# Attention scores: the causal mask moved from VectorE to TensorE, signals to ScalarE per bank, one key block's sum moved from GpSimd to TensorE

## Chip, cores and metric

The kernel runs on one core of a Trainium2 chip. The metric is the time of one execution on the device, in microseconds. Everything is computed in one launch.

## What is computed

One transformer block with modulation (adaLN), batch 4, 1024 tokens, width 1024. The attention in it has 32 query heads in groups of four to 8 key heads, head size 32, rotary positions and a causal mask:

```python
q = q * cos + _rotate_half(q) * sin
k = k * cos + _rotate_half(k) * sin
qg = q.reshape(B, N_KV_HEADS, GROUP, T, D_HEAD)
att = jnp.einsum('bhgqd,bhkd->bhgqk', qg, k) / math.sqrt(D_HEAD)
causal = jnp.tril(jnp.ones((T, T), dtype=bool))
att = jnp.where(causal[None, None, None], att, -jnp.inf)
probs = jax.nn.softmax(att, axis=-1)
ctx = jnp.einsum('bhgqk,bhkd->bhgqd', probs, v)
...
h = _layernorm(x, axis=-1) * (1 + ca) + sa
x = x + ga * _L0_attn_ref(h, Wq, Wk, Wv, Wo)
h = _layernorm(x, axis=-1) * (1 + cb) + sb
x = x + gb * _L0_ffn_ref(h, lora_A, lora_B, W, bias, lora_weights)
```

## The kernel before

It has three parts in time: projections of q, k and v (`qkv`, to about 625 us), attention (`attention`, to about 1740 us) and the output and feed-forward products (`linear_half`). The change touches attention, and a few lines of `qkv` that prepare constants for it.

Attention has 32 steps, one for each pair of batch entry and key head (`NG` = 32). A step n holds the four query heads of one key head. Two kinds of scores are computed:

- Maxima (`max_product`, L248 to L253; `max_reduce`, L263). Scores with queries on the partitions, for the row maxima alone. Their causal mask is added by TensorE: a matmul of the identity `identr` against a table `maskS`, both bf16, into the same PSUM bank (L248 where the unit is 128 keys wide, else L253). VectorE reduces each bank. At the end of a step's maxima they are turned by TensorE (L1156), copied by ScalarE and stored as two more rows of the stacked queries, so that the maximum is subtracted within the other product. The maxima of step n+1 run beside the exponentials of step n.
- Scores for the exponentials (`scores`, L1112), transposed: keys on the partitions, queries in columns. The queries are taken in two halves of 512. In half 0 there are key blocks 0 to 3, in half 1 key blocks 0 to 7; of a block on the diagonal only the columns from the diagonal on are computed, so widths are 512, 384, 256 and 128. A unit (`EXP_UNITS`, 20 a step) is two heads where the width is over 256, else four; it fills two banks of `scores` (one where the width is 128). There are two such pairs of banks (`SS` = 2), so scores of unit u wait, bank by bank, for the exponentials of unit u-2 (`s_ex`).

Twelve of the 20 units touch the diagonal (`DIAGONAL`). For these VectorE adds a mask in PSUM to the first 128 columns of every head (`mask_diagonal`, L1020) and signals `s_dm`. ScalarE (`exp`, L962 for the 128-wide unit, else L966 in two halves) waits for `s_dm` on those units and for `s_p2` on the others, which TensorE raises once per unit.

The probabilities of key block 0 go to `acc` (`p_sum`), all others to a ring of 12 places (`ring`, `p_ring`). TensorE multiplies them with v (`values`, L1133). The sums over keys are formed so: GpSimd adds the ring places to `acc` (`add`, L1072), 15 additions a step; then TensorE multiplies `acc` with ones (`sums`, L1165), and adds the last block of half 1 (`TAIL`, key block 7) straight from the ring (L1170). In the last step there is no GpSimd part, and TensorE sums every block (`last_sums`, L1148). A ring place is free when its values are done and it was added, or, for blocks of `TAIL`, when the sums are done.

The order on every engine is one list, `STEPS`, written by `group_steps`: unit after unit, with the maxima spread between them, values two units behind the scores, the sums of half 1 at unit 9 of the next step, those of half 0 at unit 16, the turn at unit 17. Each engine walks the same list and takes its part. DMA issues are SyncE's.

Of the kernel before, what the change touches and what calls it, by code (L numbers as in the profile page):

```python
# [14 lines left out]
P = 128  # L15
# [40 lines left out]
ND = len(DIAGONAL)  # L56
RING_UNITS = [u for u in range(NE) if EXP_UNITS[u][1] > 0]
NR = len(RING_UNITS)
TAIL_FROM = {0: 4, 1: 7}
# [129 lines left out]
class Shared:  # L189


    def __init__(self, nc, ctx):
        def sb(name, shape, dt=F32):
            return ctx.enter_context(nc.sbuf_tensor(name, shape, dt))
# [3 lines left out]
        self.maskS = sb("mask_q_k", [P, 2, G, P], BF16)[:, 0, :, :]  # L198
# [83 lines left out]
def qkv(nc, block, early, sh, consts, x_in, wq_in, wk_in, wv_in, c_in, wmod_in, silu_cols, mod_cols, rope_in, qk_out, v_out):  # L282
# [3 lines left out]
    with ExitStack() as ctx:  # L286
# [127 lines left out]
        def _(act):  # L414
# [60 lines left out]
            for m in range(HB):  # L475
                if m == HB - 1:
                    act.wait_ge(s_hl.sem, s_hl.at(DC * HB))
                    nc.scalar.activation(sh.identr, ident, ACT.Copy).then_inc(sh.init.sem, 1)
                    for i in range(G):
                        nc.scalar.activation(sh.maskS[:, i, :], consts[:, P:2 * P], ACT.Copy).then_inc(sh.init.sem, 1)  # L480
# [22 lines left out]
        def _(dve):  # L503
# [72 lines left out]
            for m in range(HB):  # L576
                if m == HB - 1:
                    dve.wait_ge(s_hl.sem, s_hl.at(DC * HB))
                    nc.vector.memset(sh.mhl.bitcast(F32), 0.0).then_inc(sh.init.sem, 1)
                    nc.vector.memset(sh.negm[:, 1, :, 0:WIDE[0]], LARGE).then_inc(sh.init.sem, 1)  # L580
                    dve.wait_ge(sh.init.sem, sh.init.at(G + 5))
# [62 lines left out]
        def _(pe):  # L644
# [29 lines left out]
            def first_max(i):  # L674
                if i == 0:
                    pe.wait_ge(sh.init.sem, sh.init.at(G + 5))
# [64 lines left out]
def attention(nc, block, sh, consts, qk_in, v_in, wmod_in, silu_cols, mod_cols, modv, pre, cs, wo_in, la_in, lb_in, lw_in, s_pre, ctx_out, sums_out, inv_t):  # L741


    with ExitStack() as ctx:
# [22 lines left out]
        def count(name, step=1):  # L767
            return Count(nc, ctx, name, step)
# [4 lines left out]
        s_p2, s_ex, s_pv, s_dm = count("exp_scores"), count("probs_ready", 2), count("values_done"), count("diagonal_masked")  # L773
# [163 lines left out]
        def _(act):  # L937

            def exp(n, u):
                hf, j, hs, lo, w = EXP_UNITS[u]  # L940
                if u in DIAGONAL:
                    act.wait_ge(s_dm.sem, s_dm.at(ND * n + DIAGONAL.index(u) + 1))
                else:
                    act.wait_ge(s_p2.sem, s_p2.at(NE * n + u + 1))
# [16 lines left out]
                if w == P:  # L961
                    nc.scalar.activation(p, src, ACT.Exp, scale=SM_SCALE).then_inc(s_ex.sem, 2)  # L962
                else:
                    per = len(hs) // 2
                    for a in range(2):
                        nc.scalar.activation(p[:, a * per:(a + 1) * per, :], src[:, a * per:(a + 1) * per, :], ACT.Exp,  # L966
                                             scale=SM_SCALE).then_inc(s_ex.sem, 1)
# [45 lines left out]
        def _(dve):  # L1013
# [3 lines left out]
            def mask_diagonal(n, u):  # L1017
                at, heads = scores_of(n, u)[:, :, 0:P], len(EXP_UNITS[u][2])
                dve.wait_ge(s_p2.sem, s_p2.at(NE * n + u + 1))
                nc.vector.tensor_tensor(at, at, consts[:, 2 * P:3 * P].rearrange("p (a n) -> p a n", a=1).broadcast_to([P, heads, P]),  # L1020
                                        ALU.add).then_inc(s_dm.sem, 1)

# [19 lines left out]
            for step in STEPS:  # L1042
                kind, n = step[0], step[1]
                if kind == "scores" and step[2] in DIAGONAL:
                    mask_diagonal(n, step[2])
                elif kind == "mod":
# [47 lines left out]
        def _(pe):  # L1094
# [3 lines left out]
            def scores(n, u):  # L1098
# [9 lines left out]
                for a in range(len(hs) // per):  # L1108
                    h0 = hs[0] + a * per
                    if at >= SS:  # L1110
                        pe.wait_ge(s_ex.sem, s_ex.at(at - SS) + a + 1)
                    last = nc.tensor.matmul(o[a], ks[n % QS][0:KS, j * P:(j + 1) * P],  # L1112
                                            qs[n % QS][0:KS, h0:h0 + per, lo:lo + w], start=True, stop=True)
                last.then_inc(s_p2.sem, 1)
# [542 lines left out]
```

## Time and profile before

| | |
|---|---|
| median of 3 runs | 2504.25 us (2503.09 to 2514.14) |
| span of the profiled execution | 2510.1 us |
| granted TensorE clock, mean | 0.990 |
| TensorE matmul, busy | 2433.2 us, 13716 instructions |
| VectorE, busy | 1698.5 us |
| GpSimd, busy | 1650.9 us |
| ScalarE, busy | 1046.8 us |

The profile is of one execution. Times are in us from the start of the span, unless marked ns. PE is TensorE's matmul and PEld its weight load, which runs beside the matmuls; DVE is VectorE, ACT ScalarE, POOL GpSimd. The start of a matmul is recorded, its end is modelled, so a busy PE row alone doesn't tell that it works at its pace: differences between starts do. Lines are those of the kernel before. An fp32 product with 32 columns of weights appears as two instructions for each head.

### The profile page before, as it was taken

What the parts mean: (1) busy time and instruction counts of PE and PEld (TensorE: products, weight loads), DVE (VectorE), ACT (ScalarE), POOL (GpSimd) and SP (SyncE); (2) the same over time, 40 slices, a digit from 0 to 9 for tenths busy, and PEclk for the clock granted to TensorE, in tenths of its full rate; (3) what the DMA queues carried; (4) which work ended last, traced back from release to release, by engine and by line L of the source; (5) the groups of instructions that cost most, each with busy time, mean ns of one, the idle gap of its engine ahead of it and who ended that gap; (6) DMA issues with size and microseconds to landing.
All of it is one profiled execution on the core that took longest, in us unless ns stands there. A gap on an engine that the chain in (4) does not pass through costs nothing. (4 is left out here: it accounts for less than half of the span.)

```text
span 2510.1 us, 36950 instructions
## 1 busy us (share of the span) xinstructions
PE 2433.2 (97%) x13716; PEld 1678.6 (67%) x13716; DVE 1698.5 (68%) x2878; ACT 1046.8 (42%) x1873; POOL 1650.9 (66%) x865
## 2 busy tenths in 40 slices
PE   5999999999999999999999999998999999999998
PEld 3788888887555555555555555554688788888886
DVE  4766666677888887888878888873655354455553
ACT  3433333331666666666666666665211111111111
POOL 3743333341798998999989999993755455555543
PEclk9999999999999999999999999999999999999999
DMA  6532333351535325344233334312433333333330
GB/s 229 201 118 85 115 113 116 122 155 72 161 99 145 73 66 160 82 114 108 66 89 82 82 94 137 82 48 93 134 97 96 100 94 101 110 93 100 110 93 25
DMA packets 179727, 267.49 MB, mean 107 GB/s; under 512 B 20508, under 2 KB 113884, under 8 KB 178400
## 3 DMA queue, kind: packets, MB, share of 16 engines
q1 hardware_dynamic: 179552, 265.13, 36.0%
q8 instruction: 113, 1.85, 0.3%
q14 instruction: 62, 0.51, 0.1%
HBM read 183.22 MB, written 80.81 MB: 105 GB/s over the span
## 5 line engine op out<-in xcount | busy, mean ns | idle before, releaser
L1072 POOL TENSOR_TENSOR p_sum<-p_sum,p_ring 128x1024 f32<-128x1024 f32 (+2 forms) x465 | 991.4, 2159 | 81.0 <-PE ctx_ps L1133 59.7
L263 DVE TENSOR_REDUCE neg_max<-scores_q 128x1 f32<-128x512 f32 (+1 forms) x1168 | 708.7, 655 | 124.0 <-PE scores_q L250 66.0
L966 ACT ACTIVATE p_ring<-scores 128x512 f32<-128x512 f32 (+1 forms) x896 | 453.0, 565 | 243.1 <-DVE scores L1020 178.6
L250 PE MATMUL scores_q<-k_stack,q_stack 96*128 96x512 f32 (+1 forms) x1473 | 442.6, 380 | 3.0 <-DVE neg_max L263 2.0
L1112 PE MATMUL scores<-q_stack,k_stack 98*128 98x512 f32 (+1 forms) x1216 | 423.6, 425 | 12.3 <-ACT p_ring L966 8.8
L617 POOL TENSOR_TENSOR roped_hilo<-roped_hilo 128x512 fp32r<-128x512 f32 x80 | 105.8, 1322 | 339.7 <-ACT roped_hilo L459 339.7
L1112 PEld LDWEIGHTS scores<-q_stack,k_stack 98*128 98x128 f32 x1216 | 198.4, 192 | 175.4 <-ACT p_ring L966 93.2
L250 PEld LDWEIGHTS scores_q<-k_stack,q_stack 96*128 96x128 f32 x1473 | 266.2, 192 | 71.2 <-DVE neg_max L263 36.3
L666 PE MATMUL proj_ps<-h_hi,w_hi 128*128 128x512 f32 x752 | 300.3, 399 | 0.7 <-POOL w_lo L606 0.7
L666 PE MATMUL proj_ps<-h_hi,w_lo 128*128 128x512 f32 x752 | 294.3, 391 | 0.0
L666 PE MATMUL proj_ps<-h_lo,w_hi 128*128 128x512 f32 x752 | 293.6, 390 | 0.0
L1504 POOL TENSOR_TENSOR h_scaled<-h_scaled,mod_now 128x512 f32<-128x512 f32 x64 | 65.4, 1043 | 329.8 <-DVE h_scaled L1449 329.7
L1020 DVE TENSOR_TENSOR scores<-scores,consts 128x256 f32<-128x256 f32 (+1 forms) x384 | 197.4, 515 | 92.0 <-PE scores L1112 91.5
L1133 PE MATMUL ctx_ps<-p_ring,v 128*32 128x512 f32 (+3 forms) x2560 | 232.4, 470 | 0.0
L1576 PE MATMUL pf<-we_hi,h_hi 128*128 128x512 f32 x512 | 200.2, 391 | 6.5 <-POOL h_lo L1508 6.5
L1576 PE MATMUL pf<-we_hi,h_lo 128*128 128x512 f32 x512 | 200.0, 391 | 0.0
L1576 PE MATMUL pf<-we_lo,h_hi 128*128 128x512 f32 x512 | 199.9, 390 | 0.0
L1529 PE MATMUL po<-wo_hi,ctx_hi 128*128 128x512 f32 x496 | 197.2, 398 | 1.9 <-issue 1.9
L1529 PE MATMUL po<-wo_hi,ctx_lo 128*128 128x512 f32 x496 | 194.2, 392 | 0.0
L1529 PE MATMUL po<-wo_lo,ctx_hi 128*128 128x512 f32 x496 | 194.2, 391 | 0.0
L447 ACT COPY proj_raw<-proj_ps 128x512 f32<-128x512 f32 x96 | 56.3, 587 | 325.0 <-PE proj_ps L666 324.5
L1401 DVE TENSOR_TENSOR gated<-po,ga 128x512 f32<-128x512 f32 x64 | 44.2, 691 | 199.3 <-PE po L1529 178.3
(178 smaller groups left out, 3709.9 us busy)
## 6 DMA issues: line engine op xcount, KB each, us to landing
q_stack<-qk_t SPq DMA_DIRECT2D x96, 512.0 KB, 6.9
qk_t<-roped_hilo SPq DMA_DIRECT2D x80, 512.0 KB, 2.8
x_in<-in_L_attn_resid SPq DMA_DIRECT2D x32, 512.0 KB, 6.3
ctx_t<-ctx_raw SPq DMA_DIRECT2D x64, 256.0 KB, 5.6
prefetched<-in_L_wmod SPq DMA_DIRECT2D x4, 4096.0 KB, 13.3
prefetched<-ctx_t SPq DMA_DIRECT2D x31, 512.0 KB, 4.1
prefetched<-inv_t SPq DMA_DIRECT2D x124, 128.0 KB, 5.5
k_stack<-qk_t SPq DMA_DIRECT2D x96, 128.0 KB, 8.8
```

The lines of the kernel that those rows point to most:

```text
L250: last = nc.tensor.matmul(dst[:, a, :], qs[0:MHI, h, i * P:(i + 1) * P], ks[0:MHI, lo:lo + w], start=not first and (a == 0 or not diag), s ...
L263: nc.vector.tensor_reduce(sh.negm[:, lo // HALF, hs[0]:hs[-1] + 1, i:i + 1], src, AX.X, ALU.max, negate=True).then_inc(sh.s_mx.sem, 1)
L617: nc.gpsimd.tensor_tensor(lo, lo.bitcast(F32), qst[r % QST][:, 0, :].bitcast(F32), ALU.subtract).then_inc(s_rl.sem, 1)
L666: last = nc.tensor.matmul(pps[e % PPS][:, :], w[a][c][:, k, :], h[m % 2][i][:, k, :], start=(k == 0 and n == 0), stop=(k == DC - 1 and n = ...
L966: nc.scalar.activation(p[:, a * per:(a + 1) * per, :], src[:, a * per:(a + 1) * per, :], ACT.Exp, scale=SM_SCALE).then_inc(s_ex.sem, 1)
L1020: nc.vector.tensor_tensor(at, at, consts[:, 2 * P:3 * P].rearrange("p (a n) -> p a n", a=1).broadcast_to([P, heads, P]), ALU.add).then_inc ...
L1072: nc.gpsimd.tensor_tensor(a, a, probs(n, u), ALU.add).then_inc(s_ap.sem, 1)
L1112: last = nc.tensor.matmul(o[a], ks[n % QS][0:KS, j * P:(j + 1) * P], qs[n % QS][0:KS, h0:h0 + per, lo:lo + w], start=True, stop=True)
L1133: last = nc.tensor.matmul(cps[DH * h:DH * (h + 1), lo - hf * HALF:HALF], V[:, b % 2, j, g * DH:(g + 1) * DH], p[:, a, :], start=(j == 0), ...
L1504: nc.gpsimd.tensor_tensor(v, v, cur[:, 4 * h:4 * h + 4, 1:2].broadcast_to([P, 4, P]), ALU.add).then_inc(s_hf.sem, 1)
L1529: last = nc.tensor.matmul(po[h][:, :], cs[slot][a][:, k, :], wo[w][:, k, h * HALF:(h + 1) * HALF], start=(k == 0 and n == 0), stop=(k == D ...
L1576: mm = nc.tensor.matmul(pf[h][:, :], hs[a][:, k, :], we[w][:, k, h * HALF:(h + 1) * HALF], start=(k == 0 and n == 0), stop=(k == DC - 1 an ...
```

## The change

- The table `maskT` is kept beside `maskS`; both are written during the projections, each by one ScalarE instruction that repeats a 128x128 block four times (before: four instructions for `maskS`). The counts that others wait for change from 9 to 7.
- In `scores`, each bank of a diagonal unit gets a second matmul, `identr` against `maskT`, into the first 128 columns of every head: 128 columns where a bank holds one head, 256 with two, 512 with four. VectorE's `mask_diagonal` and the semaphore `s_dm` go.
- TensorE raises `s_p2` after each bank, twice a unit (by 2 at once for the 128-wide unit), and ScalarE's second half waits for the second.
- `TAIL_FROM` of half 1 is 6 and not 7: GpSimd no longer adds key block 6 of half 1 (14 additions a step), and `sums` takes it straight from the ring.

```diff
--- before.py
+++ after.py
@@ -53,10 +53,9 @@
             EXP_UNITS.append((_hf, _j, _hs, _lo, _n))
 NE = len(EXP_UNITS)
 DIAGONAL = [u for u in range(NE) if EXP_UNITS[u][3] == P * EXP_UNITS[u][1]]
-ND = len(DIAGONAL)
 RING_UNITS = [u for u in range(NE) if EXP_UNITS[u][1] > 0]
 NR = len(RING_UNITS)
-TAIL_FROM = {0: 4, 1: 7}
+TAIL_FROM = {0: 4, 1: 6}
 QUADS = [[u for u in range(NE) if EXP_UNITS[u][:2] == k] for k in sorted(set(e[:2] for e in EXP_UNITS))]
 NQ = len(QUADS)
 QUAD_OF = {u: q for q in range(NQ) for u in QUADS[q]}
@@ -195,7 +194,8 @@
 
         q0, self.V, q1 = sb("q_stack0", [P, G, T], F32R), sb("v", [P, 2, TT, KV * DH]), sb("q_stack1", [P, G, T], F32R)
         self.qs, self.ks = [q0, q1], [sb(f"k_stack{i}", [P, T], F32R) for i in range(2)]
-        self.maskS = sb("mask_q_k", [P, 2, G, P], BF16)[:, 0, :, :]
+        masks = sb("masks", [P, 2, G, P], BF16)
+        self.maskS, self.maskT = masks[:, 0, :, :], masks[:, 1, :, :]
         self.identr = sb("ident_b", [P, 2, P], BF16)[:, 0, :]
         self.mhl = sb("neg_max_hilo", [P, P], F32R)[:, :]
         self.mrow = sb("neg_max_rows", [2 * G * TT, P], F32R)[:, :]
@@ -476,8 +476,9 @@
                 if m == HB - 1:
                     act.wait_ge(s_hl.sem, s_hl.at(DC * HB))
                     nc.scalar.activation(sh.identr, ident, ACT.Copy).then_inc(sh.init.sem, 1)
-                    for i in range(G):
-                        nc.scalar.activation(sh.maskS[:, i, :], consts[:, P:2 * P], ACT.Copy).then_inc(sh.init.sem, 1)
+                    for i, table in enumerate((sh.maskS, sh.maskT)):
+                        one = consts[:, (i + 1) * P:(i + 2) * P].rearrange("p (a n) -> p a n", a=1)
+                        nc.scalar.activation(table, one.broadcast_to([P, G, P]), ACT.Copy).then_inc(sh.init.sem, 1)
                 for c in range(NC):
                     take(m, c)
                     if c in TURN_V:
@@ -578,7 +579,7 @@
                     dve.wait_ge(s_hl.sem, s_hl.at(DC * HB))
                     nc.vector.memset(sh.mhl.bitcast(F32), 0.0).then_inc(sh.init.sem, 1)
                     nc.vector.memset(sh.negm[:, 1, :, 0:WIDE[0]], LARGE).then_inc(sh.init.sem, 1)
-                    dve.wait_ge(sh.init.sem, sh.init.at(G + 5))
+                    dve.wait_ge(sh.init.sem, sh.init.at(7))
                 for c in range(NC):
                     if m + 1 < HB:
                         for k in TURN_H.get(c, ()):
@@ -673,7 +674,7 @@
 
             def first_max(i):
                 if i == 0:
-                    pe.wait_ge(sh.init.sem, sh.init.at(G + 5))
+                    pe.wait_ge(sh.init.sem, sh.init.at(7))
                 n, m = FIRST_MAXIMA[i]
                 if m == 0:
                     pe.wait_ge(sh.s_st[n].sem, sh.s_st[n].at(1))
@@ -770,7 +771,7 @@
         s_one, s_k2 = count("ones_ready"), count("k_stack2_ready")
         s_st, s_v, s_mr = sh.s_st, sh.s_v, sh.s_mr
         s_mx, s_ml, s_mt, s_me = sh.s_mx, sh.s_ml, sh.s_mt, sh.s_me
-        s_p2, s_ex, s_pv, s_dm = count("exp_scores"), count("probs_ready", 2), count("values_done"), count("diagonal_masked")
+        s_p2, s_ex, s_pv = count("exp_scores", 2), count("probs_ready", 2), count("values_done")
         s_ap = count("probs_added_pool")
         s_sm, s_st2, s_ce = count("sums_ready"), count("sums_taken"), count("ctx_taken")
         s_co, s_so = ([count(f"{n}{i}", 16) for i in range(2)] for n in ("ctx_stored", "sums_stored"))
@@ -938,10 +939,7 @@
 
             def exp(n, u):
                 hf, j, hs, lo, w = EXP_UNITS[u]
-                if u in DIAGONAL:
-                    act.wait_ge(s_dm.sem, s_dm.at(ND * n + DIAGONAL.index(u) + 1))
-                else:
-                    act.wait_ge(s_p2.sem, s_p2.at(NE * n + u + 1))
+                act.wait_ge(s_p2.sem, s_p2.at(NE * n + u) + (2 if w == P else 1))
                 if j == 0:
                     if n >= 2:
                         act.wait_ge(s_sm.sem, s_sm.at(2 * (n - 2) + hf + 1))
@@ -963,6 +961,8 @@
                 else:
                     per = len(hs) // 2
                     for a in range(2):
+                        if a:
+                            act.wait_ge(s_p2.sem, s_p2.at(NE * n + u + 1))
                         nc.scalar.activation(p[:, a * per:(a + 1) * per, :], src[:, a * per:(a + 1) * per, :], ACT.Exp,
                                              scale=SM_SCALE).then_inc(s_ex.sem, 1)
 
@@ -1013,12 +1013,6 @@
         def _(dve):
             dve.wait_ge(sh.s_pj.sem, sh.s_pj.at(NC * HB))
             nc.vector.memset(ones[:, :], 1.0).then_inc(s_one.sem, 1)
-
-            def mask_diagonal(n, u):
-                at, heads = scores_of(n, u)[:, :, 0:P], len(EXP_UNITS[u][2])
-                dve.wait_ge(s_p2.sem, s_p2.at(NE * n + u + 1))
-                nc.vector.tensor_tensor(at, at, consts[:, 2 * P:3 * P].rearrange("p (a n) -> p a n", a=1).broadcast_to([P, heads, P]),
-                                        ALU.add).then_inc(s_dm.sem, 1)
 
             def mod_rows(i):
                 part, ps = PARTS[i][0], mp[BANK[("mod", i)]]
@@ -1041,9 +1035,7 @@
 
             for step in STEPS:
                 kind, n = step[0], step[1]
-                if kind == "scores" and step[2] in DIAGONAL:
-                    mask_diagonal(n, step[2])
-                elif kind == "mod":
+                if kind == "mod":
                     mod_rows(n)
                 elif kind == "max":
                     max_reduce(nc, dve, sh, mp[BANK[step]], n, step[2])
@@ -1109,9 +1101,12 @@
                     h0 = hs[0] + a * per
                     if at >= SS:
                         pe.wait_ge(s_ex.sem, s_ex.at(at - SS) + a + 1)
+                    diag = u in DIAGONAL
                     last = nc.tensor.matmul(o[a], ks[n % QS][0:KS, j * P:(j + 1) * P],
-                                            qs[n % QS][0:KS, h0:h0 + per, lo:lo + w], start=True, stop=True)
-                last.then_inc(s_p2.sem, 1)
+                                            qs[n % QS][0:KS, h0:h0 + per, lo:lo + w], start=True, stop=not diag)
+                    if diag:
+                        last = nc.tensor.matmul(o[a][:, :, 0:P], identr, sh.maskT[:, 0:per, :], start=False, stop=True)
+                    last.then_inc(s_p2.sem, 2 if w == P else 1)
 
             def max_scores(n, m):
                 if m == 0:
```

## Rows read from the trace of the kernel before

**Rows 1.** The page, busy time of each engine (share of the span) xinstructions.

```profile
PE 2433.2 (97%) x13716; PEld 1678.6 (67%) x13716; DVE 1698.5 (68%) x2878; ACT 1046.8 (42%) x1873; POOL 1650.9 (66%) x865
```

**Rows 2.** Windows: length, PE, PEld, DVE, ACT, POOL busy (instructions), PEclk, DMA share, GB/s.

```profile
760.00:1640.00 880.00, 869.54 (x6080) 470.47 (x6076) 722.07 (x1390) 561.00 (x1095) 817.23 (x384) 1.00 0.39 101
```

**Rows 3.** Timeline: start, length, engine, line, op, out<-in: two turns of maxima.

```profile
1146.05 0.28 PE L1156 MATMUL scores_q<-consts,neg_max_hilo 128*128 128x128 f32 x1
...
1179.95 0.28 PE L1156 MATMUL scores_q<-consts,neg_max_hilo 128*128 128x128 f32 x1
```

**Rows 4.** Waits, 760 to 1640 us: total us, times, longest us.

```profile
ACT p_ring L966 <- DVE scores L1020: 148.0, 179, 4.9
...
POOL p_sum L1072 <- PE ctx_ps L1133: 44.3, 25, 2.8
...
PE scores L1112 <- ACT p_ring L966: 5.3, 22, 0.3
```

**Rows 5.** Groups by line: count, busy us, mean ns, idle before (second: 760 to 1640).

```profile
L1020 DVE TENSOR_TENSOR scores<-scores,consts 128x256 f32<-128x256 f32 (+1 forms) x384 | 197.4, 515 | 92.0 <-PE scores L1112 91.5
...
L1072 POOL TENSOR_TENSOR p_sum<-p_sum,p_ring 128x1024 f32<-128x1024 f32 x255 | 600.0, 2377 | 48.4 <-PE ctx_ps L1133 39.7 <-POOL p_sum L1072 8.1 <-ACT p_ring L966 0.7
```

**Rows 6.** Timeline of TensorE around the pause at 1156 us.

```profile
1155.09 0.63 PE L250 MATMUL scores_q<-k_stack,q_stack 96*128 96x512 f32 x2
...
1156.02 0.40 PE L250 MATMUL scores_q<-k_stack,q_stack 96*128 96x512 f32 x1
1156.66 0.50 PE L1112 MATMUL scores<-q_stack,k_stack 98*128 98x512 f32 x1 [0.24 <-ACT p_ring L966]
...
1157.67 0.28 PE L253 MATMUL scores_q<-mask_q_k,ident_b 128*128 128x256 bf16 x1
```

**Rows 7.** Timeline of ScalarE and VectorE before that pause.

```profile
1156.12 0.87 ACT L966 ACTIVATE p_ring<-scores 128x384 f32<-128x384 f32 x2 [0.66 <-DVE scores L1020]
...
1155.66 0.42 DVE L1020 TENSOR_TENSOR scores<-scores,consts 128x256 f32<-128x256 f32 x1
```

**Rows 8.** Timeline at the turn: weight load with its wait, products.

```profile
1146.63 0.19 PEld L250 LDWEIGHTS scores_q<-k_stack,q_stack 96*128 96x128 f32 x1 [0.27 <-DVE neg_max L263]
...
1146.63 0.45 PE L250 MATMUL scores_q<-k_stack,q_stack 96*128 96x384 f32 x1
...
1148.16 0.50 PE L250 MATMUL scores_q<-k_stack,q_stack 96*128 96x512 f32 x1
```

**Rows 9.** Timeline at 1172 us: two masks, one product between; its weight loads.

```profile
1172.02 0.23 PE L253 MATMUL scores_q<-mask_q_k,ident_b 128*128 128x128 bf16 x1
...
1172.39 0.23 PE L253 MATMUL scores_q<-mask_q_k,ident_b 128*128 128x128 bf16 x1
...
1172.02 0.10 PEld L253 LDWEIGHTS scores_q<-mask_q_k,ident_b 128*128 128x128 bf16 x1 [0.26 <-issue]
1172.02 0.20 PEld L250 LDWEIGHTS scores_q<-k_stack,q_stack 96*128 96x128 f32 x1
```

**Rows 10.** Timeline of TensorE: masks of 256 and 128 columns beside 384-column products.

```profile
1143.58 0.28 PE L253 MATMUL scores_q<-mask_q_k,ident_b 128*128 128x256 bf16 x1
...
1143.88 0.23 PE L253 MATMUL scores_q<-mask_q_k,ident_b 128*128 128x128 bf16 x1
...
1145.49 0.34 PE L250 MATMUL scores_q<-k_stack,q_stack 96*128 96x384 f32 x1
1145.67 0.23 PE L253 MATMUL scores_q<-mask_q_k,ident_b 128*128 128x128 bf16 x1
...
1145.98 0.23 PE L253 MATMUL scores_q<-mask_q_k,ident_b 128*128 128x128 bf16 x1
```

**Rows 11.** Timeline of TensorE: values of two key blocks, sums of one.

```profile
1152.58 0.86 PE L1133 MATMUL ctx_ps<-p_ring,v 128*32 128x256 f32 x16
...
1165.79 0.43 PE L1170 MATMUL scores_q<-p_ring,ones_v 128*32 128x128 f32 x8
```

**Rows 12.** Timeline of TensorE: the sums that wait for GpSimd in the last step.

```profile
1709.22 1.93 PE L1165 MATMUL scores_q<-p_sum,ones_v 128*32 128x512 f32 x8 [2.82 <-POOL p_sum L1072]
```

## The prediction

> **What bounds the kernel now.** I read the page first: TensorE's matmul row is busy 97% of the span, GpSimd's 66%, VectorE's 68% [rows 1]. The ends of matmuls are modelled, so this is a suspicion and no proof. Second, the stretch of whole steps of attention, 760 to 1640 us: TensorE 869.5 of 880 us at a granted clock of 1.00, GpSimd 817.2, VectorE 722.1, ScalarE 561.0 [rows 2]. Two engines could set the pace, TensorE or GpSimd. Third, the period. The turn of the maxima (L1156) runs once a step, at 1146.05 and again at 1179.95, 33.90 us later, so 26 steps lie in the stretch [rows 3]. Fourth, who waits for whom in it. TensorE's longest pause in sum is for ScalarE's exponentials, 5.3 us in 22 places. ScalarE waits 148.0 us for VectorE's mask addition, and GpSimd 44.3 us for TensorE's values [rows 4]. So ScalarE is late because of the masks, but TensorE hardly is, and GpSimd waits for TensorE, not the other way about. I conclude that a step costs what TensorE's instructions cost and about 1 us of pauses (below). A change that gives TensorE work in order to free VectorE pays for it here.
>
> **Masks leave VectorE.** 384 additions, twelve a step, 515 ns each [rows 5]: 6.2 us of VectorE's time a step. VectorE isn't the bound, so this is worth only the pauses that it causes on TensorE. I found two.
>
> The first is at 1156. VectorE adds the mask of the second 384-wide unit at 1155.66, ScalarE starts at 1156.12 after 0.66 us of idling for it [rows 7], and TensorE's scores come at 1156.66. The four matmuls before 1156.02 ran 0.23 us apart, so they were due at 1156.25: 0.41 us. Behind them the row at 1156.66, two of 512 and two of 256 columns, takes 1.01 us until the mask at 1157.67, where that pace makes 0.71: 0.30 us more, since the weights weren't loaded ahead [rows 6]. Together 0.71 us, in 22 of 26 steps [rows 4]. With the mask on TensorE, ScalarE can start when its own previous exponentials end, 0.66 us sooner, more than the 0.41. I take the pause as gone: 31 x 22/26 x 0.71 = 18.6 us.
>
> The second is at the turn. A maximum waits 0.27 us for its bank, which VectorE, busy with mask additions, frees late. From 1146.63 to 1148.16 TensorE does a 384 product, two pairs of mask and 512 product, a 512 product and the start of a mask [rows 8]; by the pace of other rows 0.18 + 2 x 0.37 + 0.23 + 0.04 = 1.19 us, against 1.53. The 0.34 us goes too, I take it, with VectorE's 6.2 us: 31 x 0.34 = 10.5 us. The bounds of both together are 0 and 29 us.
>
> **Masks arrive on TensorE.** Per step 22 matmuls of the bf16 identity against the mask: in each half, the 512-wide and the 384-wide units give 4 + 4 of 128 columns, the 256-wide unit 2 of 256, the 128-wide unit 1 of 512. That is 4096 columns. The kernel does this for the maxima already, so the price can be read where a mask stands in the same sequence as no mask:
> - with a 512 product: mask at 1172.02, next mask at 1172.39, so 0.37 us for the two [rows 9], less 0.235 for the product alone [rows 6]: 0.135. The weight rows tell why: the identity takes 0.10 us to load, the weights of the product behind it 0.20, and a 128-column mask is too short to cover them [rows 9].
> - with a 384 product: 1145.67 to 1145.98 is 0.31, less 0.18 for the product alone (1145.49 to 1145.67): 0.13 [rows 10].
> - a mask of 256 with a 384 product: 1143.58 to 1143.88, 0.30, less 0.18: 0.12 [rows 10].
> - a mask of 512: between the 0.135 of a short mask and the 0.23 of a 512 product. It does cover the load behind it, so it is nearer to the product; I take 0.20.
>
> A step: 8 x 0.135 + 8 x 0.13 + 4 x 0.12 + 2 x 0.20 = 3.0 us. Thirty-one full steps: 93 us. In the last step, which has no maxima, TensorE is less dense and ScalarE the slower of the two; I add 1 us for it (bounds 0 and 3).
>
> The Trainium skill ("TensorE: Matmul & The Clock Gate", section "Back-to-back issue gap") gives about 56 ns for an isolated 128-column matmul and about 81 ns in a stream of weight loads and matmuls. By its 81 ns, with 109 and 216 ns for 256 and 512 columns, a step of masks would be an estimated 2.2 us and 31 steps 67 us. No pair read here shows that price.
>
> **Signals bank by bank.** TensorE now counts after each bank, and ScalarE waits once more between its halves. Queued behind that wait on ScalarE are its own next exponentials and copies; TensorE's scores two units on wait for those. Since the first bank is reported earlier than today and the second no later, no one is late by it. ScalarE has 561 of 880 us to do [rows 2]: 0.
>
> **Key block 6 into the sums.** GpSimd loses one addition of 128x1024 a step, 2377 ns [rows 5]. It waits for TensorE already [rows 4], so this is worth nothing in the steady part. At the end TensorE waits 2.82 us for GpSimd before the sums at 1709.22 [rows 12]. One addition less, and a slower TensorE ahead of it, end that: -2.8 us. TensorE gets four fp32 products of 256 columns, in eight instructions, a step. Sixteen instructions for a 256 and a 128 block are a row of 0.86 us, the eight of a 128 block one of 0.43 [rows 11]; the difference is 0.43, and 31 x 0.43 = 13.3 us. The ring place of this block is now held until the sums of the half (unit 9 of the next step); its next user is unit 14 of that step, so no wait comes in. The last step sums every block on TensorE today and is unchanged. The two constant tables, made by two ScalarE instructions in place of four during the projections, lie beside TensorE's products: 0.
>
> **The sum.** 93 + 1 + 13.3 - 18.6 - 10.5 - 2.8 = +75 us. The profiled execution's span is 2510.1 us, 5.9 above the median of 2504.25 and inside the three runs; the difference goes onto the median: 2579 us, +3.0%.
>
> **The rivals.**
> 1. The masks cost their columns only: 4096 columns at 2.4 GHz, the level of a granted clock of 1.00, is 1.71 us a step, 54.6 us for 32. Then 54.6 + 13.3 - 18.6 - 10.5 - 2.8 = +36, 2540 us. For it: a mask's own weights load fast. Against: 0.135 in place of 0.053 in the pairs read. The skill's page named above comes near this case with its 56 ns. Chance 0.16.
> 2. Not slower: TensorE's busy row is only its modelled ends, and the chain VectorE, ScalarE, bank paces the step. VectorE would then give back its 6.2 us, masks and sums would fill TensorE's hidden waits, and the next bound is GpSimd: 817.2 us in 26 steps, less 2.4, is 29.1 us, with its 1.7 us of waiting for TensorE 30.8. From 33.9 this is -3.1 us a step, -96 us: 2408 us. Hidden waits of over 3.4 us a step (3.0 + 0.43) turn the sign. Against: at 1172 VectorE does no mask, and yet the pairs cost the same as at 1145. Chance 0.05.
> 3. The masks cost more: each exposes the whole weight load behind it, 0.20 us [rows 9], because in the scores that load also carries the wait for ScalarE. 22 x 0.20 = 4.4 us a step, 136 us; 136 + 1 + 13 - 32 = +118, 2622 us. Against: in the pairs read that load stands behind the mask too. Chance 0.08.
> 4. It doesn't do what it says: ScalarE still waits, for TensorE in VectorE's place, and neither pause goes. 75 + 29 = +104, 2608 us. Chance 0.12.
>
> The forecast, with the terms as taken, has 0.59 and by itself 2563 to 2598. The range for 8 in 10 reaches to rivals 1 and 4: 2540 to 2611. About 0.5% is what a measurement of this kernel can tell from no change. Faster by over that: 0.04, within: 0.02, slower: 0.94.
>
> **What would show it.** The turns (L1156) 36.3 us apart instead of 33.9. A mask of 128 in the scores with its 512 product within 0.37 us. TensorE's pauses for ScalarE near 0, ScalarE idle for TensorE and no longer for VectorE. VectorE near 530 us of 880, GpSimd near 700. The pause of 2.8 us ahead of the last sums gone. If the masks' places were 0.06 us, or the period stayed under 34.5, the prediction would be wrong in its main term; if the period is right and a pause at the second 384-wide unit still stands, the credit was.

## The result and the profile after

The changed kernel takes 2561.88 us (median of 4 runs, 2560.55 to 2563.33) against 2504.11: ratio 1.0223, 95% interval 1.0208 to 1.0239. The forecast was 2579 us, with 2540 to 2611 as its range: slower as forecast, 17 us less than forecast.

The page after, busy time of each engine and the group of the new masks (columns as in [rows 1] and [rows 5]; in the changed kernel scores are L1105, their masks L1108, the turn L1151, the GpSimd additions L1064):

```profile
PE 2506.1 (98%) x14567; PEld 1716.1 (67%) x14668; DVE 1560.1 (61%) x2494; ACT 1041.6 (41%) x1871; POOL 1577.3 (62%) x834
...
L1108 PE MATMUL scores<-masks,ident_b 128*128 128x128 bf16 (+2 forms) x667 | 166.4, 250 | 0.0
```

VectorE has 138 us less to do and GpSimd 74 us less, and the kernel is slower. A stretch as long as that of [rows 2] shows why (windows, same columns): TensorE pauses 1.7 us in 880 and not 10.5.

```profile
770.00:1650.00 880.00, 878.29 (x6378) 473.12 (x6451) 573.67 (x1018) 523.00 (x1027) 708.36 (x337) 1.00 0.37 94
```

The waits of that stretch. ScalarE no longer waits for VectorE (148.0 us in [rows 4]) but for TensorE's masks; GpSimd's wait for TensorE has grown from 44.3 to 163.5 us; of TensorE's own pauses one row of 1.1 us is left.

```profile
POOL p_sum L1064 <- PE ctx_ps L1128: 163.5, 48, 7.4
ACT p_ring L966 <- PE scores L1108: 104.6, 96, 4.1
...
PE scores_q L250 <- DVE neg_max L263: 1.1, 3, 0.4
```

The period, from the timeline of TensorE at two turns as in [rows 3]: 36.11 us in place of 33.90.

```profile
1177.08 0.28 PE L1151 MATMUL scores_q<-consts,neg_max_hilo 128*128 128x128 f32 x1
...
1213.19 0.28 PE L1151 MATMUL scores_q<-consts,neg_max_hilo 128*128 128x128 f32 x1
```

All 31 turns, before and after (the line's own view: lengths min, median, max, then first and last start). From first to last it is 1032.7 us before and 1098.4 after: +65.7 us in 30 steps, 2.19 each. A few steps are longer than the others; an ordinary one, the median of the 30, takes 36.12 us in place of 33.90, and "turns apart" below is this median.

```profile
L1156 PE MATMUL scores_q<-consts,neg_max_hilo x31: 272/280/280, 659.9 to 1692.6; 128*128 128x128 f32 x31
L1151 PE MATMUL scores_q<-consts,neg_max_hilo x31: 279/279/279, 659.3 to 1757.7; 128*128 128x128 f32 x31
```

That is more than the 49.3 us between the two spans. The rest was given back elsewhere: 0.6 us before the first turn, 6.3 us from the last turn to the last product of attention (44.0 us before, 37.7 after, differences of starts), and 9.6 us after attention (773.6 and 764.0 us, from that product to the end of the span), in a part that the change doesn't touch. The last of these is taken up in the experiments, the one before it in the section on the prediction.

### The profile page after: what moved, and what is told of

It reads as the page before. It is cut to its first block and busy times, and to the rows that moved or that the text cites. A ratio compares the mean times of both kernels' runs of the same rounds, so it can differ in the third digit from the quotient of the medians.

```text
span 2559.4 us, 38305 instructions
## 1 busy us (share of the span) xinstructions
PE 2506.1 (98%) x14567; PEld 1716.1 (67%) x14668; DVE 1560.1 (61%) x2494; ACT 1041.6 (41%) x1871; POOL 1577.3 (62%) x834
## 5 line engine op out<-in xcount | busy, mean ns | idle before, releaser
L1064 POOL TENSOR_TENSOR p_sum<-p_sum,p_ring 128x768 f32<-128x768 f32 (+1 forms) x434 | 917.1, 2143 | 219.6 <-PE ctx_ps L1128 209.1
L263 DVE TENSOR_REDUCE neg_max<-scores_q 128x1 f32<-128x512 f32 (+1 forms) x1168 | 708.5, 658 | 380.3 <-PE scores_q L253 272.5
L1105 PE MATMUL scores<-q_stack,k_stack 98*128 98x512 f32 (+1 forms) x1216 | 461.6, 445 | 3.1 <-ACT p_sum L966 1.2
L250 PE MATMUL scores_q<-k_stack,q_stack 96*128 96x512 f32 (+1 forms) x1473 | 457.9, 396 | 2.3 <-DVE neg_max L263 2.3
L1105 PEld LDWEIGHTS scores<-q_stack,k_stack 98*128 98x128 f32 x1216 | 222.4, 195 | 149.2 <-issue 134.1
L966 ACT ACTIVATE p_sum<-scores 128x512 f32<-128x512 f32 x256 | 138.2, 595 | 140.2 <-PE scores L1108 74.1
L1108 PE MATMUL scores<-masks,ident_b 128*128 128x128 bf16 (+2 forms) x667 | 166.4, 250 | 0.0
```

The source lines that it names most:

```text
L250: last = nc.tensor.matmul(dst[:, a, :], qs[0:MHI, h, i * P:(i + 1) * P], ks[0:MHI, lo:lo + w], start=not first and (a == 0 or not diag), s ...
L263: nc.vector.tensor_reduce(sh.negm[:, lo // HALF, hs[0]:hs[-1] + 1, i:i + 1], src, AX.X, ALU.max, negate=True).then_inc(sh.s_mx.sem, 1)
L1064: nc.gpsimd.tensor_tensor(a, a, probs(n, u), ALU.add).then_inc(s_ap.sem, 1)
L1108: last = nc.tensor.matmul(o[a][:, :, 0:P], identr, sh.maskT[:, 0:per, :], start=False, stop=True)
```

## The experiments

They were run in three groups, each beside the kernel before, whose median in them was 2508.9 (13 runs), 2508.6 (23) and 2507.4 us (28); ratios are to that. Beside the changed kernel it was 2504.11 in four runs, so a total here can lie 3 to 5 us above what the result lets expect.

### The two parts alone

`masks_only` is the changed kernel with this edit:

```diff
-TAIL_FROM = {0: 4, 1: 6}
+TAIL_FROM = {0: 4, 1: 7}
```

> The changed kernel with key block 6 of the second half back on GpSimd (15 additions a step); masks and signals stay as changed. If the two parts add up and TensorE paces the step, it is 0.44 us a step faster than the changed kernel, 31 steps: 2548 us, with turns 35.7 us apart. If GpSimd's relief was worth something, because GpSimd and not TensorE is what the step waits for, it is no faster than 2562 or slower.

Measured: 2553.93 us, ratio 1.0175 (1.0149 to 1.0201). Its turns are 35.69 us apart, as expected; the total is 6 us above the 2548 expected, about as much as the kernel before lies higher in this group.

`block6_only` is the kernel before with the opposite edit.

> The kernel before with key block 6 of the second half summed by TensorE straight from the ring; VectorE still adds the masks. TensorE theory: turns 34.3 us apart instead of 33.9, +13.6 us, less up to 2.8 us of waiting for GpSimd at the end: 2515 to 2518 us. Rival, a shared bound with GpSimd: 2504 or less.

Measured: 2520.27 us, ratio 1.0040 (1.0027 to 1.0053), 2 us above the expected range. Turns 34.32 us apart.

The parts add up: 0.43 us a step for key block 6 with masks on TensorE (36.12 - 35.69), 0.42 without (34.32 - 33.90). GpSimd's 2.4 us less a step bought nothing in a step. Its price can be seen in the timeline of the changed kernel, where the row of sums from the ring holds 16 instructions and 0.86 us, against 8 and 0.43 in [rows 11]:

```profile
1196.78 1.07 PE L1160 MATMUL scores_q<-p_sum,ones_v 128*32 128x512 f32 x8
1197.64 0.86 PE L1165 MATMUL scores_q<-p_ring,ones_v 128*32 128x256 f32 x16
```

### What the masks cost while VectorE had them

`no_mask` is the kernel before with no mask on the transposed scores:

```diff
-                if u in DIAGONAL:
-                    act.wait_ge(s_dm.sem, s_dm.at(ND * n + DIAGONAL.index(u) + 1))
-                else:
-                    act.wait_ge(s_p2.sem, s_p2.at(NE * n + u + 1))
+                act.wait_ge(s_p2.sem, s_p2.at(NE * n + u + 1))
...
-                if kind == "scores" and step[2] in DIAGONAL:
-                    mask_diagonal(n, step[2])
-                elif kind == "mod":
+                if kind == "mod":
```

> The kernel before with no mask at all on the transposed scores (VectorE's additions are left out, ScalarE waits for TensorE at once, and the exponent is scaled by 0.05 so that unmasked scores stay finite). It measures what VectorE's masks cost today. My reading of the two traces: 1.0 us a step of pauses and 3 to 6 us in the last step, so 2465 to 2470 us, turns 32.9 us apart. If the pauses were the 0.94 us of the prediction: 2472. If a mask on TensorE costs its columns only (1.71 us a step), this kernel must lie at 2562 - 13.6 - 54.6 = 2494.

Measured: 2491.64 us, ratio 0.9923 (0.9896 to 0.9951), turns 33.23 us apart. This was a miss: I had expected 2465 to 2470. All that VectorE's masks cost is 0.67 us an ordinary step (0.53 by the mean of the 30), some 17 us in the run, and not 0.94 or 1.0. The diff leaves out two lines in which ScalarE's exponent is scaled by 0.05. The pause at the second 384-wide unit of [rows 6] is gone, but of the waits at the turn [rows 8] half is left without any mask. The same sequence as there, from a 384 product to a 512 product, in `no_mask`:

```profile
1142.09 0.37 PE L250 MATMUL scores_q<-k_stack,q_stack 96*128 96x384 f32 x1
...
1143.46 0.47 PE L250 MATMUL scores_q<-k_stack,q_stack 96*128 96x512 f32 x1
```

It takes 1.37 us: 1.53 with VectorE's masks, 1.19 by the pace of other rows. So 0.18 us of that wait was there without any mask.

The expectation also gave a total, 2494 us, at which a mask on TensorE would cost its columns only, and 2491.64 is near it. The total can't decide this: between the two profiles the changed kernel takes 3.3 us less before the first turn, 5.6 less from the last turn to the end of attention and 5.5 less after it, and 81.7 us more in the 30 steps. The steps decide.

From here to the changed kernel it is 36.12 - 33.23 = 2.89 us an ordinary step, some 0.43 of it key block 6, so 22 masks cost 2.45 us net (2.3 by the means of the 30). That is neither 1.71 (their columns) nor 3.0 (their places). The two timelines side by side show where the difference is. Most units of two masks cost 0.25 us. The 128-wide unit of the first half, however, costs nothing. In `no_mask`, from its scores (L1107) to the next mask of the maxima:

```profile
1151.52 0.39 PE L1107 MATMUL scores<-q_stack,k_stack 98*128 98x512 f32 x1
1151.75 0.88 PE L250 MATMUL scores_q<-k_stack,q_stack 96*128 96x512 f32 x3
1152.47 0.28 PE L253 MATMUL scores_q<-mask_q_k,ident_b 128*128 128x256 bf16 x1
```

and in the changed kernel, with a mask of 512 columns in between:

```profile
1188.58 0.40 PE L1105 MATMUL scores<-q_stack,k_stack 98*128 98x512 f32 x1
1188.82 0.39 PE L1108 MATMUL scores<-masks,ident_b 128*128 128x512 bf16 x1
1188.86 0.82 PE L250 MATMUL scores_q<-k_stack,q_stack 96*128 96x512 f32 x3
1189.53 0.28 PE L253 MATMUL scores_q<-masks,ident_b 128*128 128x256 bf16 x1
```

Both take 0.95 us. The three products of `no_mask`, one of 512 and two of 256 columns, take 0.72 us until the mask behind them, where the pace of [rows 6] and [rows 8] makes 0.47, in a row that calls TensorE busy all the time; the mask fell into that. What it waits for stands in the row of the weight loads: a bank of the maxima, which VectorE frees with its reduction (L263). VectorE does no mask here, so this hole is the reductions' own.

```profile
1152.13 0.30 PEld L250 LDWEIGHTS scores_q<-k_stack,q_stack 96*128 96x128 f32 x2 [0.41 <-DVE neg_max L263]
```

At the turn some more goes the same way. From the turn to the mask of the maxima ahead of the next values it is 2.27 us in `no_mask` (1141.51 to 1143.78) and 2.57 in the changed kernel (1177.08 to 1179.65): two masks of 256 columns and one of 512 cost 0.30 us together, where two of 256 alone cost 0.25 elsewhere.

### Columns or weight load

`wide_masks` makes 16 of the 22 masks twice as wide, the new half zeros (the lines that make the wider table aren't shown):

```diff
-                    if diag:
+                    if diag and per == 1:
+                        last = nc.tensor.matmul(o[a][:, :, 0:2 * P], identr, sh.maskW[:, :, :], start=False, stop=True)
+                    elif diag:
                         last = nc.tensor.matmul(o[a][:, :, 0:P], identr, sh.maskT[:, 0:per, :], start=False, stop=True)
```

> The changed kernel with every mask of 128 columns widened to 256 by 128 columns of zeros (16 of the 22 masks of a step); the result is the same. If the place of a mask is set by the weight load behind it, the columns cost nothing: 2562 us within 5, turns 36.1 us apart. If its columns set it, 16 x 53 ns x 32 = 27 us more: 2589 us, turns 37.0 us apart.

Measured: 2562.94 us, ratio 1.0214 (1.0186 to 1.0242), turns 36.11 us apart. The 2048 added columns a step cost nothing that can be seen. In its timeline a mask of 256 columns with its 512 product takes 0.36 us, where one of 128 takes 0.37 in [rows 9]:

```profile
1186.11 0.28 PE L1111 MATMUL scores<-mask_wide,ident_b 128*128 128x256 bf16 x1
1186.15 0.48 PE L1108 MATMUL scores<-q_stack,k_stack 98*128 98x512 f32 x1
1186.47 0.28 PE L1111 MATMUL scores<-mask_wide,ident_b 128*128 128x256 bf16 x1
```

`masks_paired` asks the same question from the other side. It is the changed kernel with both products of a unit first and both masks after them:

```diff
-                    if diag:
-                        last = nc.tensor.matmul(o[a][:, :, 0:P], identr, sh.maskT[:, 0:per, :], start=False, stop=True)
-                    last.then_inc(s_p2.sem, 2 if w == P else 1)
+                    if not diag:
+                        last.then_inc(s_p2.sem, 2 if w == P else 1)
+                if diag:
+                    for a in range(len(hs) // per):
+                        nc.tensor.matmul(o[a][:, :, 0:P], identr, sh.maskT[:, 0:per, :], start=False, stop=True
+                                         ).then_inc(s_p2.sem, 2 if w == P else 1)
```

> The changed kernel with the two masks of a unit issued one behind the other after both products (product, product, mask, mask in place of product, mask, product, mask). Only the second mask then has a slow weight load behind it; behind the first stands the identity again, 0.10 us to load. Weight-load theory: a pair costs about 0.185 us in place of 0.25, eight pairs of 128 columns and two of 256 a step, -0.5 to -0.6 us a step: 2543 to 2547 us, turns 35.5 to 35.6 us apart. Rival, every mask costs 0.125 us as an instruction of its own whatever stands behind it: no change, 2562.

Measured: 2546.51 us, ratio 1.0150 (1.0126 to 1.0174), turns 35.47 us apart, 0.65 less than the changed kernel. Two masks in a row start 1163.00 - 1162.90 = 0.10 us before the next product, where one mask alone starts 0.04 before it (1188.82 and 1188.86 above):

```profile
1162.35 0.71 PE L1105 MATMUL scores<-q_stack,k_stack 98*128 98x512 f32 x2
1162.90 0.29 PE L1111 MATMUL scores<-masks,ident_b 128*128 128x128 bf16 x2
1163.00 0.47 PE L250 MATMUL scores_q<-k_stack,q_stack 96*128 96x512 f32 x1
```

So the first mask of a pair costs 0.06 us, and the second what one alone does. With `wide_masks` this shows that columns don't set the place of a short mask, and that masks in a row pay the rest only once, before the product behind them. A rival is left by both runs: pairing halves the slow loads behind a mask, but also the changes from a bf16 product to an fp32 one. A row of the kernel before speaks for the load:

```profile
1154.11 0.75 PE L250 MATMUL scores_q<-k_stack,q_stack 96*128 96x128 f32 x4
1154.69 0.56 PE L1112 MATMUL scores<-q_stack,k_stack 98*128 98x384 f32 x2
1154.07 0.65 PEld L250 LDWEIGHTS scores_q<-k_stack,q_stack 96*128 96x128 f32 x4
```

These are four products of 128 columns, all fp32, each with weights of its own that take 0.19 us to load. The second starts at 1154.36 and the others, and the scores behind them, 0.11 us apart, where 128 columns at the pace of a 512-column product would be 0.06. So a short product is slow before such a load with no change of type too. It also shows that the load isn't paid in full: 0.11 or 0.125 us, not 0.19. No run holds the load fast and changes the type alone.

### Signals bank by bank

`unit_signal` is the changed kernel with one signal a unit, for which ScalarE waits once (its side of the edit isn't shown):

```diff
-                    last.then_inc(s_p2.sem, 2 if w == P else 1)
+                last.then_inc(s_p2.sem, 2)
```

> The changed kernel with one signal a unit to ScalarE, as before, in place of one a bank. If TensorE paces the step and ScalarE only waits for it: 2562 us within 4, turns 36.1 us apart. If the bank-wise signal carries part of what the masks gave back, slower by over 5 us.

Measured: 2567.47 us, ratio 1.0235 (1.0211 to 1.0258). Turns 36.12 us apart, the same to 0.01 us. The median is 5.6 us above the changed kernel's, which came from other runs; the ratios' intervals overlap. A step doesn't see the signals. The 5.6 us lie at the edge of what I had called a refutation, and the profiled spans (2562.6 and 2559.4) differ by 2.1 us in the 30 steps, 0.7 in the last one and 0.3 before them. Whether they matter outside the ordinary steps stays open.

### Only the masks that caused the pause

`hybrid_3_5` moves 2 of 12 units' masks, paired, and leaves the others with VectorE and key block 6 with GpSimd (the main lines, against the changed kernel):

```diff
+ON_PE = [3, 5]
+ON_DVE = [u for u in DIAGONAL if u not in ON_PE]
...
+                if u in ON_DVE:
+                    act.wait_ge(s_dm.sem, s_dm.at(len(ON_DVE) * n + ON_DVE.index(u) + 1))
+                else:
+                    act.wait_ge(s_p2.sem, s_p2.at(NE * n + u) + (2 if w == P else 1))
```

> The kernel before with only two of the twelve masks of a step on TensorE: those of the second 384-wide unit and of the 128-wide unit of the first half (units 3 and 5), where the pause stands that VectorE causes. Key block 6 stays on GpSimd, masks of a unit are paired, signals are per bank where TensorE masks. Credit 0.46 us (the difference of the kernel without masks from the one before at this place), cost 0.19 for unit 3 and about 0 for unit 5, whose mask fell into a pause: turns 33.6 us apart, 2496 us. If masks cost 0.125 each wherever they stand and the pause stays: 34.3 us, 2516.

Measured: 2502.88 us, ratio 0.9970 (0.9958 to 0.9982), turns 33.61 us apart. The ordinary step is as expected to 0.01 us. The total is 7 us above the 2496 expected: from the first turn to the last it saves 4.6 us and not 30 times 0.29, since more of its steps are long. It measured 0.3% under the kernel before, but that is about what the mere place of TensorE's instructions moves a total (next section), and `hybrid_shifted` there, with the same attention, measured 0.9995. What is firm is the step.

`hybrid_3_5_19` adds unit 19 to that list.

> As hybrid_3_5, and the mask of the 128-wide unit of the second half (unit 19) on TensorE as well, at the turn, where VectorE's 0.69 us additions hold back banks. Credit another 0.21 us, cost 0.24 us: the same as hybrid_3_5 within 3 us. If the waits at the turn were VectorE's alone and a 512-column mask cost 0.12, 4 us faster than it.

Measured: 2506.48 us, ratio 0.9987 (0.9973 to 1.0002), turns 33.73 us apart: 0.12 us a step more, 4 us over 31 steps, where at most 3 were expected. At the turn its mask of 512 costs 0.13 us net. Relieving VectorE there returns nothing ahead of that mask: up to it the starts behind the turn are those of `hybrid_3_5`.

### The part after attention

In `masks_only`, `wide_masks`, `masks_paired` and `unit_signal` too this part takes 762.6 to 764.8 us; in the kernels that leave masks with VectorE, or out, 768.2 to 773.6. The waits of TensorE in the kernel before have two rows there that name no engine; the changed kernel has neither:

```profile
PE pt L1566 <- issue: 5.1, 2, 3.6
...
PE po L1529 <- issue: 1.9, 1, 1.9
```

The first of these stops is at 1953 us, while the rows and biases of a new batch entry are loaded. The packets of instructions in the trace come amid it: two of 8 KB at 1950.5 and 1953.6 us, one of 16 KB at 1954.6. The stop costs more than itself. Behind each of the two near 1960 us the granted clock was 0.50, the lower of its two levels (1.2 GHz), from 1957.3 to 1960.7 and from 1964.1 to 1967.6 us, and products of 512 columns stand 0.43 us apart there and 0.23 before:

```profile
1957.40:1960.70 3.30, 3.30 (x12) 2.89 (x11) 1.38 (x2) 0.63 (x1) 1.90 (x2) 0.50 1.00 289
```

The stops are 7.0 us in sum, and 6.8 us at half the clock cost an estimated 3.4: together the 9.6 us of this part, and a little more. `shift_128` tests whether the place in the instruction stream matters:

```diff
+            for _ in range(64):
+                nc.tensor.transpose(ups[0:B, 0:B], ident[0:B, 0:B], ident[0:B, 0:B])
             pe.wait_ge(s_cs.sem, s_cs.at(1))
```

> The kernel before with 64 transposes of 4x4 put at TensorE's start, where it idles some 13 us for its first input; they do nothing but move all its later instructions by 128 places (64 weight loads, 64 matmuls). In the part after attention TensorE stops in the kernel before for no engine (rows of the waits called issue), each time while instruction packets land amid the loads of a new batch entry; in the five kernels with all masks on TensorE it doesn't. If the place in the instruction stream is what matters, these stops go, as in masks_only, whose stream there is longer by 1408 = 5 x 256 + 128: the part after attention takes 764 to 766 us in place of 773.6 in the profile, 2500 us against 2508. If the masks themselves or the slower attention do it: no change.

Measured: 2501.78 us, ratio 0.9971 (0.9960 to 0.9983); the part after attention takes 762.7 us, both rows are gone, and the granted clock stays at 1.00 there. Sixty-four transposes whose result nobody uses make the kernel before 5.6 us faster by the medians, and this part 10.9 us shorter between the two profiles.

> The same with 128 such transposes, 256 places, which is the 16 KB of one instruction packet if an instruction takes 64 bytes. Stream theory: the stops come back where they were, the part after attention takes 770 to 774 us; 2507 to 2510. If any change at the start of TensorE's stream removes them: as shift_128.

`shift_256` (128 in place of 64 in that edit) measured 2508.40 us, ratio 1.0002 (0.9989 to 1.0015), with 768.6 us after attention. The stop is back, shorter, and so is one stretch at 0.50 behind it:

```profile
PE pt L1568 <- issue: 2.9, 2, 2.0
```

> hybrid_3_5 with 96 such transposes at the start, which brings its stream to the kernel before plus 384 = 256 + 128 places. Stream theory: 4 us less than hybrid_3_5, the part after attention 764 to 766 us in place of 768.2, 2498 us, ratio 0.995 to the kernel before. Rival: as hybrid_3_5, 2503, plus up to 1 us for the transposes.

`hybrid_shifted` measured 2505.61 us, ratio 0.9995 (0.9984 to 1.0005), with 770.1 us after attention. This one missed:

```profile
PE pt L1579 <- issue: 5.9, 2, 4.3
```

So the stops come and go with the place of TensorE's instructions and not with the masks, as `shift_128` and `shift_256` show. I had counted weight loads and matmuls alone. The traces also record instructions of TensorE's sequencer, 395 in the kernel before and 427 in both hybrids of units 3 and 5. With these counted in, `hybrid_shifted` lies at 160 places beyond a multiple of 256 and not at 128, and all thirteen profiles fit: the six kernels at 112 or 128 have no stop, the seven at 0, 160, 224 or 240 have one. This was fitted afterwards to single profiles; no run tested it.

The packets go with it. In the seven profiles with a stop, TensorE goes on (L1566 in the kernel before) 2.5 to 2.7 us after a packet of 16 KB starts, in all fourteen stops ahead of such a row; in the six others there are only two of 8 KB within 9 us of the first of these rows, and none by the second. The instruction rows of the DMA view, 18 us around it, before and in `shift_128`:

```profile
q8 instruction: 3, 0.05, 1.0%
q14 instruction: 2, 0.02, 0.6%
...
q14 instruction: 2, 0.02, 0.7%
```

That TensorE stops because it waits for these packets is argued from this and not tested; elsewhere in this part such packets arrive and nothing stops.

## Why the prediction was right, and where it was off

The measured 2561.88 us lies in the range of 2540 to 2611, but 1 us below the 2563 to 2598 that the forecast gave to its own terms. That it lies so near owes something to luck: within the steps two terms are off in opposite directions, by 17 and 8 us. Some 15 us outside the steps came on top.

**TensorE is the bound: right.** 2.2 us more a step with 4.3 us of busy time taken from VectorE and 2.4 from GpSimd; `block6_only` and `masks_only` show it for each.

**Masks at 3.0 us a step: the price of a mask alone was right, the net was 2.45.** Units of two masks cost 0.25 us, as 2 x 0.135 and 2 x 0.12 had it, and the reason given, the slow weight load behind a short mask, is borne out by `wide_masks` and `masks_paired` (with the rival said there). What was off is the step "so many masks by so much", which lets each mask meet a TensorE at full pace. Some met it in waits that look like work: 0.00 for the first 512-column mask and 0.05 for the second (0.30 at the turn, less 0.25 for the pair beside it), for which I had 0.20 each. The other 0.2 us are short masks at 0.25 a pair and not 0.26, and small waits that they filled. Over 31 steps the 0.55 us are 17 us of the 93. Against the rival of columns only (1.71 us a step), 2.45 and the two experiments speak plainly.

**The credits of 0.60 and 0.34 us: 0.67 us together, not 0.94.** The first was taken over all that stood late behind the pause; without masks, 0.41 us of the pause went, and 0.05 of the 0.30 that followed it. I had laid that 0.30 to weights that weren't loaded ahead. Most of it is a wait for a bank that a reduction frees, and it is there without masks too:

```profile
1157.33 0.30 PEld L250 LDWEIGHTS scores_q<-k_stack,q_stack 96*128 96x128 f32 x2 [0.37 <-DVE neg_max L263]
```

The second was half VectorE's reductions. The wait's row names the reduction (L263) [rows 8]; that mask additions ahead of it made it late was my reading, and it holds for 0.16 of the 0.34 us. This is 8 us in 31 steps in the other direction. The two errors are tied: what I booked as a credit of moving work off VectorE was partly a hole that any added mask would fill. Over the stretch of the turn they cancel: up to the next values it grew from 2.62 to 2.74 us, and the terms forecast +0.10. Together the step came out at 2.2 us, forecast 2.5, some 9 us in 30 steps.

**Key block 6: right.** 0.43 us forecast and 0.43 and 0.42 measured. The pause of 2.82 us before the last sums [rows 12] shrank to 0.56 us (3.1 us in `masks_only`, none in `block6_only`):

```profile
1770.95 1.06 PE L1160 MATMUL scores_q<-p_sum,ones_v 128*32 128x512 f32 x8 [0.56 <-POOL p_sum L1064]
```

**The last step: wrong sign for the masks, and the clock left out.** I had given it +1 us for masks, -2.8 for GpSimd. From the last turn to the end of attention it lost 6.3. Part of that is no wait. From 1708.1 to 1715.0 us, in and behind the pause of 2.82 us that ended at 1709.2, the granted clock was 0.50. From the start of the sums of [rows 12] to the start behind them it is 1.71 us (1709.22 to 1710.93), and 0.89 in the changed kernel (1770.95 to 1771.84). The changed kernel kept 1.00 from the last turn to the end of attention:

```profile
1708.20:1714.90 6.70, 5.68 (x46) 2.39 (x50) 0.00 (x0) 1.67 (x3) 0.97 (x1) 0.50 0.01 4
1757.70:1795.40 37.70, 35.54 (x313) 15.68 (x316) 0.00 (x0) 22.90 (x49) 13.20 (x7) 1.00 0.05 17
```

That is an estimated 2.9 us, half of the 5.8 from the end of the pause on. TensorE's waits there shrank by 4.3 us: 2.3 for GpSimd, 2.1 for ScalarE (rows below, before and after), 0.4 for a DMA, less 0.5 of small stops. The 0.9 us that remain the other way fit my +1 for the masks' own time.

```profile
PE scores L1112 <- ACT p_ring L966: 2.5, 6, 0.7
PE scores L1105 <- ACT p_ring L966: 0.4, 1, 0.4
```

So the term for GpSimd counted the pause and not the slow stretch that went with it, and the bounds for the masks, 0 and 3, left out that ScalarE gets its banks sooner. How the 6.3 us divide between the two parts isn't shown. `masks_only` has 41.3 us there and `block6_only` 41.4, against 44.0, each with a stretch at 0.50 half as long; but `shift_256`, whose attention is that of the kernel before, has 41.3 as well. Nor does such a pause always bring the slow stretch: `hybrid_3_5_19` pauses 2.6 us at this place and keeps 1.00.

**After attention: not in the sum.** Forecast 0, measured -9.6 us between the two profiles. Nothing in the edit says so; it is an effect of where instructions fall, which `shift_128` brings about without touching a mask. Between the profiles the miss is 26 us: 9 in the 30 steps, 2.5 for the 31st that the sum priced as a full one, 4.5 in the last, 9.6 here and 0.6 before the first turn. By the medians it is 17, because the profiled execution of the kernel before was a slow one of its kind: the prediction set its span of 2510.1 us beside the median time and found 5.9 us, but a time is 1.8 us longer than its span (2561.29 and 2559.4 us in the changed kernel), so it lay about 8 us above the median.

**Bank by bank: right in the step**, 36.12 us with and without. The constant tables and the ring place had no effect that I found.

Of the signs listed ahead: the period 36.1 (36.3 was forecast), a mask with its 512 product in 0.36 to 0.37 us (0.37), TensorE's pauses for ScalarE gone, ScalarE waiting for TensorE, GpSimd at 708 of 880 us (700) came true. VectorE stands at 574 us where I had 530: its busy time fell by 138.4 us over 32 steps, 4.3 us a step, and not by the 6.2 us that twelve lengths of 515 ns add up to, since the lengths of neighbouring instructions overlap in the rows (by 56 us in all between a mask and its neighbours).

## What to carry to other kernels

When an engine's work is moved onto the one that sets the pace, price it from a pair of rows with and without it in the same sequence; columns or busy time would have given 1.71 us a step here and not 2.45. Then move only what removes a pause: with two of twelve mask units on TensorE an ordinary step was 0.29 us shorter, with all twelve (and without the key block) 1.79 us longer. If short products of another weight have to be mixed in, put them together, since only the last one pays for what stands behind it. And where a pause goes, look at the granted clock behind it: the pause before the last sums was only half of what it cost (2.8 us, and an estimated 2.9 for the slow stretch).

## What the runs showed of the hardware that was not expected

- In this kernel a bf16 product of 128 columns with a 0.10 us weight load costs 0.125 us in front of a product whose weights load in 0.20 us; 256 columns cost the same (36.11 and 36.12 us a step); behind it, a second product with the same weights costs 0.06 us.
- A hundred or two instructions more at TensorE's start moved stops of 3 to 7 us in sum in a part of the kernel that runs 1700 us later: 773.6, 762.7 and 768.6 us for the same work at 0, 128 and 256 places. A difference of 0.2% (5.6 us between the medians) between two kernels can be that alone.
- A stop of 2 to 4 us there was followed in all seven profiles that have one by a granted clock of 0.50, for 3.4 to 6.8 us in sum; the six without a stop have none there. By the estimate above half of that comes on top of the stop.
- A row of TensorE can be called busy while it waits: three products took 0.72 us in place of 0.47, and a mask of 512 columns put before them cost nothing. The wait stands in the rows of its weight loads (0.41 us for the reduction L263).
